# Graph attention with residual LayerNorm on eight cores: another split of heads, ScalarE in the closing stage, an accumulating residual load

**Profiler page.** The page is one execution under the profiler, slowest core; times in us unless marked ns, Lnnn a source line. Parts: engine busy times, 40 slices in busy tenths (PEclk is TensorE's granted clock), DMA queues, the critical chain, the costliest instruction groups (busy, mean ns, idle before and its releaser), DMA issues.

```text
span 245.3 us, 10782 instructions; the slowest of 8 cores (242.8 to 245.3 us)
## 1 busy us (share of the span) xinstructions
PE 215.3 (88%) x4823; PEld 208.2 (85%) x4823; DVE 219.8 (90%) x373; ACT 205.2 (84%) x231; POOL 49.2 (20%) x93
## 2 busy tenths in 40 slices
PE   0699987999999999987999999999999999949800
PEld 0646977999999999987999999999999999949800
DVE  0679999999999999899999999999799999895980
ACT  2067999799999999999999999999999999980120
POOL 2003122122202221211211332213220000004350
PEclk9999999999999999999999999999999999988975
DMA  4995868778796876878888786877862300000020
GB/s 77 281 335 55 50 46 63 60 49 55 49 56 50 60 54 46 56 55 49 58 53 47 53 59 51 59 54 53 54 52 30 90 5 3 3 4 0 5 64 21
DMA packets 13262, 14.52 MB, mean 59 GB/s; under 512 B 1568, under 2 KB 12192, under 8 KB 13216
## 3 DMA queue, kind: packets, MB, share of 16 engines
q0 software_dynamic: 9216, 8.39, 51.6%
q1 hardware_dynamic: 3712, 5.44, 7.7%
q10 hardware_dynamic: 288, 0.00, 0.1%
HBM read 38.47 MB, written 0.52 MB: 159 GB/s over the span
## 4 chain that ended last, share of the span: by engine, by line
ACT 63%; DVE 12%; issue 10%; PE 8%; DMA 3%; POOL 0%; SPq 0%; POOLq 0%; DVEq 0%; ACTq 0%
ACT masks L448 55%; ACT feat L455 6%; PE ps L357 3%; DMA feat<-in_xT 3%; DVE masks L532 3%; DVE x_max L636 2%; PE ps L394 2%; DVE masks L581 1%; ACT hs L461 1%; PE ps L369 1%; PE ps L403 1%; DVE d_rows L688 1%; DVE stats L735 1%; PE ps L390 1%; DVE hs L719 1%
## 5 line engine op out<-in xcount | busy, mean ns | idle before, releaser
L448 ACT ACTIVATE masks<-d_rows,s_all 128x1024 fp8e4<-128x1024 f32 (+1 forms) x167 | 172.1, 1116 | 0.1
L394 PE MATMUL ps<-feat,masks 128*128 128x66 f16 x2560 | 165.9, 194 | 0.3 <-issue 0.2
L403 PE MATMUL ps<-feat,adj 128*128 128x132 f16 (+1 forms) x1024 | 138.1, 217 | 0.5 <-issue 0.5
L394 PEld LDWEIGHTS ps<-feat,masks 128*128 128x128 fp8e4 x2560 | 130.8, 98 | 0.6 <-issue 0.5
L390 PE MATMUL ps<-feat,masks 128*128 128x132 f16 x512 | 114.4, 223 | 7.1 <-DVE masks L581 5.8
L581 DVE TENSOR_TENSOR masks<-masks,adj 128x1024 uint32<-128x1024 uint32 (+1 forms) x66 | 78.2, 1185 | 6.1 <-ACT masks L448 4.9
L532 DVE TENSOR_SCALAR masks<-d_rows,s_all 128x1024 fp8e4<-128x1024 f32 (+1 forms) x97 | 68.0, 724 | 0.7 <-ACT d_rows L469 0.7
L294 POOL DMA_DIRECT2D adj<-in_adj x64 | 38.7, 605 | 141.7 <-DMA adj<-in_adj 115.1
L403 PEld LDWEIGHTS ps<-feat,adj 128*128 128x128 fp8e4 x1024 | 65.8, 97 | 0.6 <-issue 0.6
L400 PE MATMUL ps<-feat,masks 128*128 128x66 f16 x512 | 57.9, 194 | 0.0
L390 PEld LDWEIGHTS ps<-feat,masks 128*128 128x128 fp8e4 x512 | 50.1, 98 | 8.1 <-DVE masks L581 6.4
(11 more groups left out here) (69 smaller groups left out, 63.1 us busy)
## 6 DMA issues: line engine op xcount, KB each, us to landing
adj<-in_adj POOLq DMA_DIRECT2D x64, 128.0 KB, 4.9
feat<-in_xT SPq DMA_DIRECT2D x8, 512.0 KB, 11.0
xb<-in_x_own SPq DMA_DIRECT2D x1, 512.0 KB, 3.7
out_rows<-hs SPq DMA_DIRECT2D x4, 128.0 KB, 1.8
w_nat<-in_w_nat SPq DMA_DIRECT2D x1, 64.0 KB, 2.7
w_ext<-in_w_t SPq DMA_DIRECT2D x1, 64.0 KB, 3.7
bias_rows<-in_bias SPq DMA_DIRECT2D x1, 64.0 KB, 4.1
att<-in_att_src ACTq DMA_DIRECT2D x1, 0.5 KB, 3.1
```

What stands on the lines that cost most here:

```text
L394: pe.matmul(ps[:, t, (h - 1) * HALF:h * HALF], masks[:, slot, h, nodes], feat[:, jt, h, level * HALF:(level + 1) * HALF], start=False, sto ...
L403: mm = pe.matmul(ps[:, t, together:wide], adj8[:, jt % ADJ_RING, nodes], by_level[:, jt, level, 1, 0:own, :], start=False, stop=jt == NT - ...
L448: op = act.activation(masks[:, tile % RING, h, nodes], d_rows[:, h, nodes], ACT.Relu, bias=s_all[:, tile, h:h + 1], saturate=False)
```

**Starting point.**

| | us |
|---|---|
| median of 3 runs (range) | 247.93 (247.35 to 248.3) |
| the profiled execution's time, its span | 247.06, 245.3 |
| busy of the span: PE, DVE, ACT, POOL | 215.3, 219.8, 205.2, 49.2 |
| busy in 60 to 215 us: PE, DVE, ACT | 151.6, 150.3, 154.5 of 155 |
| busy in 215 to 222 us: PE, DVE, ACT (granted clock 0.80) | 3.9, 6.4, 4.7 of 7 |
| busy in 230 to 245 us: PE, DVE, ACT, POOL | 2.1, 8.7, 2.6, 5.6 of 15 |

**Reference program.**

```python
h_prime = (x @ weight.T).reshape(n, heads, f_out)
alpha_src = jnp.sum(h_prime * att_src, axis=-1)
alpha_dst = jnp.sum(h_prime * att_dst, axis=-1)
C = alpha_src[None, :, :] + alpha_dst[:, None, :]
tau = adj_t * jnp.exp(jnp.maximum(0.2 * C, C))
tau_sum = jnp.sum(tau, axis=1, keepdims=True)
z = jnp.einsum('mnh,nhf->mhf', adj_t * (tau / tau_sum), h_prime)
x = layernorm(x + z.reshape(n, heads * f_out) + bias)
```

**Patch.** The heads that ScalarE compares become 3, 2, 3, 2 in a cycle (from 3, 2, 3, 2, 3, 3, 2, 3), and in the last ten steps 2, 3, 2, 2, 3, ... (from 2, 3, 2, 3, ...). The bias is loaded broadcast into `xb`, and a DMA of GpSimd's queue adds the rows of `x` to it as it lands; GpSimd's addition goes. In parts 1, 2 and 3 of the closing stage ScalarE multiplies by the factor `q_own`, one operation for each row tile and head; in parts 0 and 1 it also multiplies by the inverse sum.

```diff
@@ -34,6 +34,8 @@
 HALVED = 2
 BY_NODES = 4
 PARTS = ((0, 2), (2, 4), (4, 6), (6, 8))
+TIMES_BY_SCALAR = (1, 2, 3)
+ROWS_BY_SCALAR = (0, 1)
 FIRST_OWN_PART = 2
 CUT = 2.0 ** -6
 EDGE_WORD = 0x38383838
@@ -51,9 +53,9 @@
 ACT_AT = {4: "h2", 5: "q e2", 6: "h3", 17: "e3"}
 DVE_AT = {4: "m2", 5: "x2 t2 r2", 6: "m3", 7: "x3", 8: "w2", 10: "v2", 15: "t3", 17: "r3", 19: "w3", 26: "v3"}
 ROW_HEADS = (3, 2, 1, 0)
-ACT_HEADS = (3, 2, 3, 2, 3, 3, 2, 3)
+ACT_HEADS = (3, 2, 3, 2)
 FIRST_HEADS = (2, 2, 2, 2, 2, 2, 3, 3)
-LAST_HEADS = (2, 3) * 5
+LAST_HEADS = (2, 3, 2, 2, 3, 2, 2, 3, 2, 2)
 
 
 def gat_resnorm(nc, xT, x_own, adj, w_nat_in, w_t_in, att_src, att_dst, bias, out):
@@ -124,7 +126,6 @@
         w_ext = sb("w_ext", [P, EXT])
         w_rep = sb("w_rep", [P, HEADS, P])
         xb = sb("xb", [P, DT, HF])
-        bias_rows = sb("bias_rows", [P, HF])
         inv_den = sb("inv_den", [P, DT, HEADS])
         stats = sb("stats", [P, DT, 6])
         mean_var = sb("mean_var", [P, DT, 2])
@@ -195,8 +196,10 @@
         masks_ready = sem("masks_ready")
         tile_used = sem("tile_used")
         sums_done = sem("sums_done")
+        times_done = sem("times_done")
+        rows_done = sem("rows_done")
         epi = sem("epi")
-        xb_ready = sem("xb_ready")
+        bias_in = sem("bias_in")
         residual_done = sem("residual_done")
         stats_done = sem("stats_done")
         mv_ready = sem("mv_ready")
@@ -231,7 +234,7 @@
 
         def closing_steps(k):
 
-            return 7 * k
+            return sum(6 if m in ROWS_BY_SCALAR else 7 for m in range(k))
 
         def part(k):
             return slice(*PARTS[k])
@@ -258,8 +261,7 @@
                 sp.dma_start(x_cols[:, c, :], xT[:, c * CHUNK * P:(c + 1) * CHUNK * P]).then_inc(x_in[c], 16)
 
             sp.wait_ge(masks_ready, OWN_AFTER)
-            sp.dma_start(xb[:, :, :], x_own.rearrange("(t p) k -> p t k", p=P)).then_inc(own_in, 16)
-            sp.dma_start(bias_rows[:, :], bias.rearrange("(a n) -> a n", a=1).to_broadcast([P, HF])).then_inc(own_in, 16)
+            sp.dma_start(xb[:, :, :], bias.rearrange("(a b n) -> a b n", a=1, b=1).to_broadcast([P, DT, HF])).then_inc(bias_in, 16)
             for k in range(NPART):
                 if k < NPART - 1:
                     sp.wait_ge(norm_by_scalar, k + 1)
@@ -294,14 +296,14 @@
                 gp.dma_start(adj8[:, i % ADJ_RING, :], adj[i * P:(i + 1) * P, :]).then_inc(adj_in[i % ADJ_RING], 16)
 
 
-            gp.wait_ge(masks_ready, STEPS)
-            gp.wait_ge(own_in, 32)
-            gp.tensor_tensor(xb[:, :, :], xb[:, :, :],
-                             bias_rows[:, :].rearrange("p (a n) -> p a n", a=1).to_broadcast([P, DT, HF]),
-                             ALU.add).then_inc(xb_ready, 1)
+            gp.wait_ge(bias_in, 16)
+            gp.dma_start(xb[:, :, :], x_own.rearrange("(t p) k -> p t k", p=P), accum_op=ALU.add).then_inc(own_in, 16)
 
             def residual(k):
-                gp.wait_ge(epi, closing_steps(k + 1))
+                if k in ROWS_BY_SCALAR:
+                    gp.wait_ge(rows_done, k + 1)
+                else:
+                    gp.wait_ge(epi, closing_steps(k + 1))
                 gp.tensor_tensor(y[:, part(k), :], y[:, part(k), :], xb[:, part(k), :], ALU.add).then_inc(residual_done, 1)
 
 
@@ -316,7 +318,7 @@
                     gp.wait_ge(rstd_step, 2 * k + 2)
                     gp.tensor_tensor(shift[:, part(k)], minus_mean[:, part(k)], rstd[:, part(k)], ALU.mult).then_inc(shift_ready, 1)
 
-            gp.wait_ge(xb_ready, 1)
+            gp.wait_ge(own_in, 16)
             residual(0)
             residual(1)
             power(0)
@@ -496,6 +498,27 @@
                     high(n)
 
 
+            def times_own(k):
+                act.wait_ge(sums_done, part(k).stop)
+                for t in range(part(k).start, part(k).stop):
+                    for h in range(1, OWN if k >= FIRST_OWN_PART else HEADS):
+                        op = act.activation(main[:, t, h, :], ps[:, t, (h - 1) * HALF:(h - 1) * HALF + V], ACT.Copy,
+                                            scale=q_own[:, t, h:h + 1])
+                op.then_inc(times_done, 1)
+
+            def rows_over_sums(k):
+                act.wait_ge(epi, closing_steps(k + 1))
+                for t in range(part(k).start, part(k).stop):
+                    for h in range(HEADS):
+                        op = act.activation(y[:, t, h * FO:(h + 1) * FO], main[:, t, h, 0:FO], ACT.Copy,
+                                            scale=inv_den[:, t, h:h + 1])
+                op.then_inc(rows_done, 1)
+
+            times_own(1)
+            rows_over_sums(0)
+            times_own(2)
+            rows_over_sums(1)
+            times_own(3)
             for k in range(NPART - 1):
                 act.wait_ge(shift_ready, k + 1)
                 for t in range(part(k).start, part(k).stop):
@@ -685,12 +708,15 @@
                 dve.wait_ge(sums_done, tiles.stop)
                 dve.wait_ge(q_ready, 1)
                 before = closing_steps(k)
+                if k in TIMES_BY_SCALAR:
+                    dve.wait_ge(times_done, TIMES_BY_SCALAR.index(k) + 1)
                 dve.tensor_reduce(level_sums[:, tiles, 0:blocks, :, :].rearrange("p t b q v -> p t (b q) v"),
                                   ps[:, tiles, first:first + blocks * SPAN].rearrange(
                                       "p t (c l v) -> p t c v l", c=2 * blocks, l=2), AX.X, ALU.add).then_inc(epi, 1)
-                dve.tensor_tensor(main[:, tiles, 1:own, :], by_head[:, :, :, 0, :],
-                                  q_own[:, tiles, 1:own].rearrange("p t (h o) -> p t h o", o=1)
-                                  .to_broadcast([P, n, own - 1, V]), ALU.mult)
+                if k not in TIMES_BY_SCALAR:
+                    dve.tensor_tensor(main[:, tiles, 1:own, :], by_head[:, :, :, 0, :],
+                                      q_own[:, tiles, 1:own].rearrange("p t (h o) -> p t h o", o=1)
+                                      .to_broadcast([P, n, own - 1, V]), ALU.mult)
                 dve.wait_ge(epi, before + 1)
                 dve.tensor_tensor(main[:, tiles, separate, :], level_sums[:, tiles, 0:blocks, 0, :],
                                   q_own[:, tiles, separate].rearrange("p t (h o) -> p t h o", o=1)
@@ -705,9 +731,9 @@
                 dve.tensor_tensor(main[:, tiles, 1:own, :], main[:, tiles, 1:own, :], by_head[:, :, :, 1, :], ALU.subtract)
                 dve.tensor_tensor(main[:, tiles, 0, :], main[:, tiles, 0, :], level_sums[:, tiles, 0, 1, :],
                                   ALU.subtract).then_inc(epi, 1)
-                divide(tiles, before + 4)
-
-            def divide(tiles, done):
+                divide(k, tiles, before + 4)
+
+            def divide(k, tiles, done):
                 n = tiles.stop - tiles.start
                 dve.wait_ge(epi, done)
                 dve.reciprocal(inv_den[:, tiles, :], main[:, tiles, :, FO]).then_inc(epi, 1)
@@ -715,6 +741,8 @@
                 dve.tensor_tensor(inv_den[:, tiles, :], inv_den[:, tiles, :],
                                   head_size[:, :].rearrange("p (a h) -> p a h", a=1).to_broadcast([P, n, HEADS]),
                                   ALU.mult).then_inc(epi, 1)
+                if k in ROWS_BY_SCALAR:
+                    return
                 dve.wait_ge(epi, done + 2)
                 dve.tensor_tensor(y[:, tiles, :].rearrange("p t (h f) -> p t h f", h=HEADS),
                                   main[:, tiles, :, 0:FO],
@@ -725,7 +753,7 @@
 
                 tiles = part(NPART - 1)
                 dve.wait_ge(epi, closing_steps(NPART))
-                dve.wait_ge(xb_ready, 1)
+                dve.wait_ge(own_in, 16)
                 dve.tensor_tensor(y[:, tiles, :], y[:, tiles, :], xb[:, tiles, :], ALU.add).then_inc(residual_done, 1)
 
             def moments(k):
```

**Effect.** Change in run time: +8.0%.

The changed kernel took 267.7 us (267.44 to 267.88, 4 runs) against 247.67 us before (247.35 to 248.3, 4 runs): 1.0803 times as long, 95% interval 1.0771 to 1.0835. The forecast was 248.3 us, in a range that ended at 250.2. Ratios are taken from runs in the faster of two states alone, which leaves out one of these four (267.81 us).

A forecast was written before the change was run, and what follows sets the result against it. Three engines run almost without a gap in the long mask stage, ScalarE's comparisons the largest part of the chain. Terms -0.5 (heads), +0.9 (closing stage) and 0 (residual load) sum to +0.4 us: 248.3 us, range 246.2 to 250.2.

The forecast's parts named there:

- the whole new residual path at zero: Mask stage: the accumulating load runs there and the add it replaces was off the path, so 0.
- The accumulating load at zero: Mask stage: GpSimd's queue adds the rows of x during the stage, replacing an add off the path: 0.
- The split of heads at -0.5 us: Mask stage: seven comparisons move to VectorE, 4.9 us filling its 4.9 us wait for ScalarE; slight overlap gives -0.5 us.
- The closing stage at +0.9 us: Closing stage: dropped VectorE products against new waits for ScalarE and GpSimd, net +0.9 us; +2 at 485 ns per activation.
- six small ScalarE operations: Closing stage: VectorE's second part waits for them before its first operation, about 0.23 us each, 1.4 us for six.
- the first moments: Closing stage: they also wait for eight more small ScalarE operations and GpSimd's add; no separate size given.
- the products that VectorE drops: Closing stage: one product by the inverse sum, 0.42 us, and three factor products, about 0.3 each, save some 1.1 us.
- Its two terms: Mask stage's split of heads, -0.5 us, and closing stage, +0.9 us; together +0.4 us.

**Why the prediction was wrong.**

**The main cause, which the prediction left at zero.** It put the whole new residual path at zero, since the accumulating load runs hidden in the long mask stage, and gave no thought to the load of the bias ahead of it. This zero is the step that failed. The time went from 247.67 to 267.7 us because of one of them: the load that broadcasts the bias into all eight tiles reads one 512-byte row 1024 times. With all eight cores reading, they were served one every 26.7 ns on each core, the load took 28.2 us where a plain load of the same 512 KB took 3.7, and until its end no block of instructions reached TensorE, which stopped for 22.3 us in the middle of its matmuls. Three runs isolate it. With only the residual's path put back the changed kernel took 247.42 us. With only the new residual path in the kernel before, it took 264.79 us (one time) with a stop of 20.8 us, against 247.25 us without. With the same load reading 128 different rows of `x`, eight times each, the stop was gone and the time was 246.93 us (one time; the bias is left out of that kernel's sum). No engine's work or program semaphore showed the dependence; "off the critical path" was read from engines and semaphores and left out that TensorE itself lives on a DMA queue.

**How a stop of 22.3 us became 20.0 us.** Seen from the moment when the sums of part 1 were ready (226.66 us before, 245.49 after, on the slowest cores), 18.8 us had gone by then. The stop accounts for 22.3 us, and half clock after it for about 2.9 by estimate. Given back were 4.0 us of TensorE's wait for masks (5.8 to 1.8 us): the new split of heads alone takes it to 4.6, and ScalarE and VectorE filled the ring of masks during the stop; of the other 2.4 us (22.3 + 2.9 - 4.0 - 18.8) a part is that TensorE no longer idled for masks near the end and so kept its full clock there (before, 3.6 us at 0.53); what makes up the whole was not traced. The closing stage added 1.5, which gives 20.3 of the 20.4 us between the spans of the two slowest cores (265.7 and 245.3).

**The accumulating load at zero: right.** It landed after 7.9 us in the changed kernel and 8.8 in the run with different rows, and that run had no loss.

**The split of heads at -0.5 us: right in sign, too small.** The prediction let 4.9 us of added comparisons fill 4.9 us of waiting. Alone the split gave -1.4 us (245.85 us against 247.25). The seven added comparisons cost 0.59 us each in VectorE's stream, 4.1 in all and not 4.9, while the wait for ScalarE fell from 4.9 to 0.7 us and other idle time of VectorE ahead of masks by about 1; so the last mask came 1.2 us sooner (220.44 against 221.64). That the cheaper comparisons come from more overlap of successive operations is argued, not shown. In the changed kernel this gain can't be seen: VectorE waited there 14.0 us for TensorE.

**The closing stage at +0.9 us: right in its main wait, its other terms mis-sized.** It took 1.5 us longer (18.2 against 16.75 us, in the kernel with the old residual path). The prediction added 1.4 us for six small ScalarE operations that VectorE's second part has to wait for, added some more for the first moments, which wait for eight others and for GpSimd's addition, and took off 1.1 us for the products that VectorE drops. The wait for the six was as described: 1.19 us, so 0.2 us each where 0.23 was estimated, an idle time of 2.03 us in place of 0.24, and that part began 1.3 us later against the first one. The first moments cost no idle time at all. The dropped products gave back some 0.65 us, not 1.1: a factor product of 0.28 us does not wait for the reduction before it and had run almost wholly while the operation after it waited for that reduction, so that the later operations came only 0.07 us sooner in parts 2 and 3 and 0.14 in part 1. And not counted was that GpSimd's additions, later now, meet VectorE's operations: one of 128x66 took 0.71 us in place of 0.22, one of 128x8 took 0.46 in place of 0.17, 0.78 us together. 1.3 - 0.65 + 0.78 is the 1.5. The Trainium skill, page "SBUF — State Buffer", section "SBUF: two separate sides", says that VectorE, when it reads two SBUF inputs, and GpSimd take turns at a shared port pair; both stretched operations have two SBUF inputs and lie over an addition of 0.72 us.

**The range.** Its two terms sum to +0.4 us and the same two parts measured together, without the new loads, gave 247.42 us against 247.25: so the sum of that half came out, but partly by luck: one term was 0.9 us too low in gain and the other 0.6 too low in cost, and these errors cancel. The upper bound of 250.2 held no room for an effect outside the four compute engines.

**What stays open.** The runs show that it matters whether the load reads one row or 128, and that no block of instructions comes until the load's last 2 us (three cores) or its end. They don't show whether one address, one small stretch of memory or the bias's place is what is slow. Nor do they show where the fetch waits. That the rate of the reads doubled, from about 20 to above 40 GB/s, on four cores when the others had about done points to a limit outside one core's queues; the fetch itself may stand behind the slow reads in a DMA engine, or wait at the memory. The Trainium skill, page "DMA: Bandwidth & Descriptors", section "Queues, rings and completion order", says that each DMA engine goes round its queues and takes a whole packet, some 9 to 17 descriptors and at most 64, from one before it goes on. If each of the trace's 512-byte packets is one descriptor of it, sixteen engines have 64 of them each, one every 0.43 us (16 x 26.7 ns); by estimate from the page's figures a fetch behind 17 of them would wait some 7 us, and behind 64 the whole load. The measured stop, 22.3 us, fits the upper end, but no run shows how the packets are cut.

**What to carry to other kernels.**

A load that repeats one small DRAM row many times is not cheap because its bytes are few: count its packets, and multiply by about 27 ns if they all read the same 512 bytes and all eight cores do so at once (a core that reads alone would, by estimate from the 44 to 48 GB/s, need less than half of it; no run tried that). Load the row once for each partition, or less, and make the further copies on chip: with 128 reads late in the mask stage, once the adjacency is loaded, no stop over 0.5 us was seen. That is not safe everywhere, as bursts of 128 reads beside the adjacency's loads stopped TensorE for up to 2.15 us each. And when the costliest idle time has "issue" behind it, look at the instruction queue's packets in that stretch first.

**What the runs showed of the hardware.**

- 1024 packets of 512 bytes from one DRAM row: 28.2 us to landing, about 20 GB/s with all eight cores reading, above 40 GB/s on each core for the 1 to 3 us in which the other group of four was not reading, with sixteen completion writes. From 128 rows, eight times each: 4.1 us, up to 352 GB/s.
- TensorE's stream of matmuls and weight loads takes a 16 KB block about every 5 us. When none began for 28 us (186 to 214) it stopped for 22.3 us; with bursts of 128 reads beside the adjacency's loads it stopped up to 2.15 us at a time on the slowest core. It stopped 4.8 to 5.6 us after such reads began.
- After the stop of 22.3 us the granted clock was 0.50 for 5.8 us, then 1.00.
- VectorE operations with two SBUF inputs, beside a GpSimd addition of 0.72 us: 0.71 us in place of 0.22, 0.46 in place of 0.17.
